# Attention pass of a language-model tower: another order for ScalarE's five operations of a step

### Which function is being tuned?

```python
def _int_polynomial(x_int, sf):
    c0, c1, c2 = (0.35815147, 0.96963238, 1.0)
    b_int = jnp.floor(c1 / c0 / sf)
    c_int = jnp.floor(c2 / c0 / (sf * sf))
    z = x_int * (x_int + b_int) + c_int
    return (z, c0 * sf * sf)

def log_int_softmax(x, sf, bits=BITS_S):
    x_int = x / sf
    x_int = x_int - x_int.max(axis=-1, keepdims=True)
    exp_int, _ = _int_exp(x_int, sf)
    exp_sum = exp_int.sum(axis=-1, keepdims=True)
    ratio = jnp.where(exp_int > 0.0, exp_sum / jnp.maximum(exp_int, 1.0), BIG)
    softmax_out = jnp.round(ratio)
    rounds = round_ln(jnp.maximum(softmax_out, 1.0))
    ...
attn = jnp.einsum('bhnd,bhmd->bhnm', q, k) * attn_scale
attn, a_scale = fq_act(attn)
attn = log_int_softmax(attn, a_scale)
out = jnp.einsum('bhnm,bhmd->bhnd', attn, v)
```

### What does the change do?

ScalarE's step was: square of tile 0, rounding (in six steps of eight), square of tile 1, logarithm of tile 0, logarithm of tile 1, ratio. It is now: logarithm of tile 0, square of tile 0, rounding, logarithm of tile 1, square of tile 1, ratio. No operation, wait, buffer or lag is added or removed, and the other engines' programs are the same. `log(0)` has in it the wait for the reciprocals (`s_is`) of the pair.

```diff
+                        if on(LOG):
+                            log(0)
                         if on(REM):
                             square(i, n, 0)
                         if on(0) and 2 * n not in ON_VECTOR:
                             rounded(i, n, 0)
+                        if on(LOG):
+                            log(1)
                         if on(REM):
                             square(i, n, 1)
                         if on(LOG):
-                            log(0)
-                            log(1)
                             act.wait_ge(s_ln, tile(i, n, LOG, 1) + 1)
 
                             wait_from(act, s_rmu, pair(i, n, RATIO) - 1)
```

### What does the profiler show before the change?

One profiled execution on the slowest core, in us unless ns is written; L12 is line 12 of the kernel. 1 busy time (PEld: TensorE's weight loads), 2 busy tenths in 40 slices (PEclk: granted clock), 3 DMA queues, 4 the chain that ended last, 5 costly groups with the idle time before them and its releaser, 6 DMA issues. The chain is left out here.

```text
span 4994.7 us, 75324 instructions
## 1 busy us (share of the span) xinstructions
PE 4073.0 (82%) x17154; PEld 1579.8 (32%) x17155; DVE 4254.4 (85%) x8382; ACT 3356.7 (67%) x3440; POOL 2021.1 (40%) x2005
## 2 busy tenths in 40 slices
PE   3478788787688888888888888888888536999999
PEld 1121111111122222222222222222222225876678
DVE  7869999999799999999999999999999875435555
ACT  2264444444799999999999999999999632111111
POOL 5012222222455555555555555555555230710044
PEclk9975555555555555555555555555555555999999
DMA  3030000000233333333333333333333225212233
GB/s 59 5 79 7 7 7 7 7 7 7 47 80 80 79 80 79 80 79 80 79 80 80 81 80 80 80 79 79 79 79 79 53 58 160 90 59 77 76 106 94
DMA packets 913538, 324.72 MB, mean 65 GB/s; under 512 B 828086, under 2 KB 899936, under 8 KB 913280
## 3 DMA queue, kind: packets, MB, share of 16 engines
q1 hardware_dynamic: 891976, 283.10, 23.5%
q0 software_dynamic: 21504, 40.93, 3.2%
HBM read 61.23 MB, written 61.36 MB: 25 GB/s over the span
## 5 line engine op out<-in xcount | busy, mean ns | idle before, releaser
L1135 PE MATMUL scp<-st 16*128 16x512 f16 x1536 | 790.3, 616 | 302.5 <-ACT a L1179 168.6
L1065 POOL TENSOR_SCALAR pw<-halv 128x1024 int16<-128x1024 f16 x768 | 802.1, 1044 | 540.2 <-DVE halv L1249 332.4
L1224 DVE SCALAR_TENSOR_TENSOR ex<-rem,sc,pw 128x1024 f32<-128x1024 f32 x768 | 978.4, 1274 | 47.5 <-ACT rem L1170 43.3
L1121 PE MATMUL rem<-lev,ident 128*128 128x512 f16 x1536 | 950.8, 619 | 53.4 <-POOL halv L1074 29.9
L1122 PE MATMUL rem<-halv,mident 128*128 128x512 f16 x1536 | 970.8, 632 | 0.0
L1188 ACT ACTIVATE ex<-ex,esum 128x1024 f32<-128x1024 f32 x768 | 838.0, 1144 | 0.0
L1170 ACT ACTIVATE rem<-rem,sc 128x1024 f32<-128x1024 f32 x768 | 819.6, 1076 | 20.5 <-PE rem L1122 13.1
L1201 ACT ACTIVATE rat<-ex 128x2048 uint16<-128x2048 f32 x384 | 733.7, 1911 | 19.5
L1074 POOL TENSOR_SCALAR halv<-lev,sc 128x1024 f16<-128x1024 f16 x384 | 457.5, 1191 | 678.5 <-PE rem L1122 448.8
L813 ACT ACTIVATE dab<-sdf 128x1024 f32<-128x1024 f32 x384 | 392.8, 1023 | 500.4 <-PE sdf L791 500.4
L1214 DVE TENSOR_SCALAR a<-scp,sc,nbst 128x1024 int16<-128x1024 f32 x480 | 640.8, 1335 | 95.3 <-PE scp L1135 93.8
(11 more groups left out here) (279 smaller groups left out, 5406.5 us busy)
## 6 DMA issues: line engine op xcount, KB each, us to landing
xs_scr<-zero SPq DMA_DIRECT2D x17, 768.0 KB, 6.7
xr<-xs_scr SPq DMA_DIRECT2D x136, 96.0 KB, 1.9
ys_scr<-yo SPq DMA_DIRECT2D x136, 96.0 KB, 1.6
st<-qk_scr SPq DMA_DIRECT2D x96, 64.0 KB, 2.0
st<-qk_scr POOLq DMA_DIRECT2D x96, 64.0 KB, 2.6
trb<-rmu SPq DMA_TRANSPOSE x384, 3.7
x_scr<-xT SPq DMA_DIRECT2D x16, 384.0 KB, 3.5
xT<-x_scr SPq DMA_DIRECT2D x16, 384.0 KB, 3.7
```

The source lines that it names most:

```text
L1065: g.tensor_scalar(pw2[m][:, t, :], halv[m][:, t, :], -128.0, 128.0 * (127 + 1024), ALU.mult, ALU.add).then_inc(s_p, 1)
L1121: pe.matmul(rem[t][:, cs], ident16[:, :], lev[m % 2][:, t, cs], start=True, stop=False)
L1135: ins = pe.matmul(scp[:, c * 512:(c + 1) * 512], stage[u][:, 0, q * P:(q + 1) * P], stage[u][:, 1, c * 512:(c + 1) * 512], start=True, sto ...
L1224: v.scalar_tensor_tensor(out=ex[m][:, t, :], in0=rem[t][:, :], scalar=s(KAPPA), in1=pw2[m][:, t, :].bitcast(BF16), op0=ALU.add, op1=ALU.mu ...
```

### What were the times without the change?

| | us |
|---|---|
| median of 3 runs | 4995.46 (4991.92 to 4996.14) |
| the profiled execution's own time | 4997.04 |
| its span | 4994.7 |
| ScalarE busy, whole span | 3356.7 (67%) |
| VectorE busy, whole span | 4254.4 (85%) |
| TensorE busy, whole span | 4073.0 (82%) |
| ScalarE L1188, logarithm | 768 times, mean 1.144 |
| ScalarE L1170, square | 768 times, mean 1.076 |
| ScalarE L1201, ratio | 384 times, mean 1.911 |
| ScalarE L1179, rounding | 288 times, mean 1.195 |

### Faster or slower?

The kernel now needs 5.7% more time.

| | before | after |
|---|---|---|
| median, us | 4995.46 (3 runs, 4991.92 to 4996.14) | 5279.80 (3 runs, 5279.09 to 5281.29) |
| profiled execution / span, us | 4997.04 / 4994.7 | 5281.29 / 5277.5 |

The change made the kernel slower: the ratio is 1.057, 95% interval 1.0556 to 1.0585, or 284 us.

What follows compares the result with a forecast made beforehand. ScalarE was taken to bound the pass before; afterwards a cycle through the reciprocal would, with steps of 7.64 and about 7.4 us, mean 7.58 against 6.89. Over 384 steps, less overlap, 255 us more: 5250 us, between 5185 and 5290.

Steps and rivals of the forecast that it cites:

- ScalarE bounds the pass before: Attention pass before the change: ScalarE is the limit, busy 494.87 of 500 us, against 475.91 for VectorE.
- The cycle of a step with rounding: Steps where ScalarE rounds: the longest way from one reciprocal to the next, through logarithm, square, scores and VectorE's rounding, 7.64 us.
- the second exponential's need of the second square: Between ScalarE and VectorE: a step's reciprocal needs its second exponential, which needs its second square, closing a new cycle.
- The cycle of the step in which VectorE rounds twice: Two steps of eight: VectorE's own work fills the cycle, 6.56 us mean plus 0.75 of a rounding, less overlaps, about 7.4.
- The mean work that the prediction started from: VectorE's busy time per mean step before the change: 475.91 / 72.5 = 6.56 us.
- chains that overlap better than assumed: Over the 384 steps: an allowance for overlap, taken off the added step time to give a loss of 255 us.
- The gain of 0.15 us a step: ScalarE ahead of the ratio: a square fills the wait for the second logarithm, 2.21 us becoming about 2.06.
- The other side: Between VectorE and ScalarE: the reciprocal always comes in time, ScalarE stays full, only 0.15 us remains: 4938 us; faster 0.04.

### Why was the prediction right, and which term was too small?

The prediction was 5250 us, between 5185 and 5290, and slower at 0.94; measured were 5279.8, 30 us above the point, on the side and within the range that were given.

**The main cause.** In the order of the change, the logarithm at the head of ScalarE's step needs the reciprocal that VectorE makes at the end of the step before, and the square and rounding queued behind that logarithm are what VectorE needs to make the next one. This is a cycle of 7.68 us in the six steps of eight in which ScalarE rounds, where a step took about 7.12 us before. In the other two, VectorE rounds both tiles and needs 7.55 us from reciprocal to reciprocal; before, ScalarE went through them in 6.02 us without waiting, and now it has to wait. Putting that one logarithm behind the square and the rounding, with the rest of the new order kept, brought 5279.8 down to 4956.5 us; moving only that logarithm to the head of the old order, with all else of the old order kept, gave 5279.9. It is the whole cost.

**That ScalarE bounds the pass before: right.** It was busy 494.9 of 500 us, with 0.0 us idle ahead of its logarithms. After the change it is busy 445.4 of 500 us, and over the whole pass it stands idle 325.0 us ahead of them, 324.8 of that for the reciprocal.

**The cycle of a step with rounding, said to be 7.64 us: right within 0.04.** The prediction reached the cycle by way of the second exponential's need of the second square, but its sum went through the scores and VectorE's rounding, and that is the way the trace shows. With the second square put back ahead of the second logarithm, so that it ended earlier, nothing was gained (5279.9 us). The trace after has 7.68 (3010.21 to 3017.89). Its terms: 0.18 from the reciprocal's start to the logarithm's, 1.06 for the logarithm, 1.00 for the square, 2.31 from ScalarE's rounding through the scores to VectorE's, 1.27 for VectorE's rounding, 1.86 from the exponential to the reciprocal's start. The reciprocal's place on VectorE is part of it, as the last term has in it the multiplication of the ratio's bits that stands ahead of it: with the reciprocal moved ahead of that multiplication, the term fell by 0.55 us and the kernel went from 5279.8 to 5143.6 us, with ScalarE's program untouched.

**The cycle of the step in which VectorE rounds twice, said to be "about 7.4 us": the term that was too small.** It measures 7.55 (reciprocals at 3025.57 and 3033.12). VectorE is indeed full in it: all its operations between the two follow without a gap. But both such steps of a group of eight also hold the copy of the attention output from PSUM, which only two steps of eight have. The mean work that the prediction started from spreads that copy over all steps. The rows after show it in its place:

```profile
3025.57 0.15 DVE L1266 RECIPROCAL esum<-esum 128x2 f32<-128x2 f32 x1
...
3026.23 0.34 DVE L1233 TENSOR_SCALAR av<-avp,sc 128x128 f32 x1
3026.49 0.74 DVE L1241 TENSOR_SCALAR lev<-a,sc 128x2048 f16<-128x2048 int16 x1
...
3033.12 0.15 DVE L1266 RECIPROCAL esum<-esum 128x2 f32<-128x2 f32 x1
```

The copy takes 0.26 us from its start to the next, of which the mean holds a quarter; the missing three quarters, 0.2 us, are about the size of the miss. The length could have been read from the kernel before, where VectorE took the same time for such a step:

```profile
3021.63 0.14 DVE L1264 RECIPROCAL esum<-esum 128x2 f32<-128x2 f32 x1
...
3029.18 0.15 DVE L1264 RECIPROCAL esum<-esum 128x2 f32<-128x2 f32 x1
```

There it cost ScalarE little. ScalarE's four steps from 3006.26 to 3033.86 took 7.12, 7.11, 6.02 and 7.35 us, 27.60 in all. VectorE took 7.55 us while ScalarE took 6.02, and 6.20 for the next (3029.18 to 3035.38); the logarithms that need the reciprocal of 3029.18 began at 3031.65, so of the 3.2 us of room 2.3 were left. After the change the four take 7.67, 7.68, 7.68 and 7.55 us from reciprocal to reciprocal (3002.54 to 3033.12), 30.58 in all. Of the 2.98 us more, 1.53 fall in the one step of four in which VectorE rounds twice. So half of the loss is that an uneven engine can no longer even out.

With 7.68 and 7.55 the mean is 7.65, not 7.58, and against 6.89 over 384 steps that is 291 us; the pass itself, from the first logarithm to the last, grew from 2642.9 to 2930.7 us, by 287.8. The 0.04 us in six steps of eight and the 0.15 in two are worth about the same, 12 and 14 us. The prediction also took off some 10 us for "chains that overlap better than assumed", and of that at most the 3 us between 291 and 288 came: in this cycle each operation waits for the one before.

**The gain of 0.15 us a step from a square between the second logarithm and the ratio: right, and hidden.** The ratio has to wait until its logarithm's results are written. Before, it began 0.04 us after the logarithms had ended, where other operations of ScalarE begin some 0.08 us before the end of their forerunner. With the first logarithm out of the cycle the gain shows: 7.12 to 6.97 us a step, and 39 us of the kernel. Of the 0.15, the gap itself is 0.13: two logarithms unimpeded take 2.08 us there to the start of the next operation, where the prediction took 2.06. In the change itself it is worth nothing, since ScalarE waits for the reciprocal anyway: with logarithm and ratio adjacent again the time stayed at 5279.9. The Trainium skill, "Perfetto Trace Analysis", section "DVE / Act Engine Instruction (TENSOR_ADD, Activation, etc)", says that the profiler's end of such an instruction is when the memory has acknowledged its writes, while the next may start to fetch once it has finished executing; by that rule neighbours overlap and a semaphore comes at the recorded end, and the trace agrees: a square from 3010.16 to 3011.24 and the logarithm from 3011.16, but the ratio only from 3013.38, 0.03 us after the logarithms' end at 3013.35.

**That alternating functions costs nothing by itself** was taken for granted. The runs bear it out: with ScalarE's order and instructions those of the change, moving VectorE's reciprocal alone took 136 us off. The trace does too: a logarithm behind a square starts 1.00 us after it, a square behind a logarithm 1.04 to 1.06 after it, and no time is left between them for anything else. The Trainium skill, "ScalarE: Activation LUTs", section "Table sets: the hidden batching unit", says that one table set has both the logarithm and the exponential, so that going from one to the other loads nothing; this case's trace agrees, with 2.21 us from the start of two logarithms to that of the ratio.

**The other side, 4938 us if VectorE ran far enough ahead:** it can't (it now stands idle 282.4 us for ScalarE's squares), as its last exponential of a step needs ScalarE's second square of the same step. The time that this rival gave is nearly that of the order which has the gain without the cycle, 4956.5.

### What carries over to other kernels?

When two engines feed each other, list for each value that crosses between them how long after its making it is used, and what stands behind the waiting instruction in the same queue: an operation moved to the head of a step can close a cycle even though its data dependence is unchanged. The cost is the length of that cycle less the time that a step took before, added up over the steps. Where steps are of different kinds, each kind is summed by itself and not from a mean: an engine whose long steps were evened out by short ones, as long as there was room, has them counted in full once every step waits for its last result. A gap between a producer and a consumer on the same engine is worth filling, but with work whose input is old.

### What did the hardware show that was not expected?

A logarithm of 128 x 1024 with a scale read per row took 1.04 us from its start to the next operation's, one without a scale 0.94: about 0.1 us for the operand, 38 us over 384 of them in a pass that ScalarE bounds. Whether the operand's fetch or something else in the instruction takes it was not tested.
